# Context transposes move from TensorE to VectorE in the first stage of an attention and expert kernel

**Profile.** How to read it: one execution, slowest core, us unless ns; L and a number is a source line. 1 busy time by engine, 2 the same in 40 slices (tenths; PEclk the granted TensorE clock), 3 DMA queues, 4 the chain that set the end, 5 groups by cost and what they waited for, 6 DMA issues and landing times.

```text
span 6749.9 us, 117010 instructions
## 1 busy us (share of the span) xinstructions
PE 6562.7 (97%) x33628; PEld 5808.5 (86%) x33629; DVE 3518.2 (52%) x6639; ACT 2590.2 (38%) x4522; POOL 2087.1 (31%) x1999
## 2 busy tenths in 40 slices
PE   7989999999999899997999999999999999999999
PEld 6768888888888688886999999999999999999998
DVE  5657777777777643443444444444445444444443
ACT  3446666666666522221223232322223223332322
POOL 0010000100100023333445454444545545554553
PEclk9999999999999999998999999999999999999999
DMA  6442221222212233332545454555546545554553
GB/s 211 182 157 96 82 92 69 79 96 82 75 68 82 94 120 106 109 109 89 131 109 137 109 137 109 128 118 123 124 109 152 123 109 137 138 138 110 128 119 70
DMA packets 526342, 768.83 MB, mean 114 GB/s; under 512 B 217024, under 2 KB 352321, under 8 KB 526146
## 3 DMA queue, kind: packets, MB, share of 16 engines
q1 hardware_dynamic: 253218, 473.89, 20.7%
q0 software_dynamic: 110016, 292.17, 19.9%
q10 hardware_dynamic: 163040, 1.95, 1.4%
HBM read 527.10 MB, written 250.09 MB: 115 GB/s over the span
## 4 chain that ended last, share of the span: by engine, by line
PE 52%; DMA 0%; issue 0%; ACTq 0%; POOL 0%; DVE 0%; SPq 0%; ACT 0%; DVEq 0%; POOLq 0%
PE d_gate L61 6%; PE d_up L61 6%; PE d_gate L60 6%; PE d_gate L62 6%; PE d_up L62 6%; PE d_up L60 6%; PE d_yps L62 6%; PE d_yps L61 6%; PE d_yps L60 6%; PE d_hturn L1573 1%; DMA d_raw<-in_L_ffn_down_proj 0%; DMA out_rows<-d_y,d_slots 0%; ACTq L1496 0%; POOL d_x L1445 0%; DMA d_x<-x1n,d_rows 0%
## 5 line engine op out<-in xcount | busy, mean ns | idle before, releaser
L1445 POOL DMA_INDIRECT d_x<-x1n,d_rows x1088 | 1105.3, 1016 | 356.9 <-issue 346.6
L1455 POOL DMA_INDIRECT out_rows<-d_y,d_slots x272 | 478.5, 1759 | 1441.7 <-issue 890.1
L60 PE MATMUL d_gate<-d_w_hi,d_xT_hi 128*128 128x384 f32 x2176 | 759.2, 349 | 44.6 <-DVE d_xT_lo L67 43.6
L61 PE MATMUL d_gate<-d_w_lo,d_xT_hi 128*128 128x384 f32 x2176 | 738.8, 340 | 0.0
L61 PE MATMUL d_up<-d_w_lo,d_xT_hi 128*128 128x384 f32 x2176 | 736.5, 338 | 0.0
L62 PE MATMUL d_gate<-d_w_hi,d_xT_lo 128*128 128x384 f32 x2176 | 736.5, 338 | 0.0
L60 PE MATMUL d_up<-d_w_hi,d_xT_hi 128*128 128x384 f32 x2176 | 734.8, 338 | 0.0
L62 PE MATMUL d_up<-d_w_hi,d_xT_lo 128*128 128x384 f32 x2176 | 734.4, 338 | 0.0
L1504 ACT ACTIVATE d_xT_hi<-d_turned 128x512 fp32r<-128x512 f32 x544 | 313.9, 625 | 946.4 <-PE d_up L62 867.1
L60 PE MATMUL d_yps<-d_w_hi,d_hT_hi 128*128 128x512 f32 x1632 | 643.1, 394 | 2.1 <-DVE d_hT_lo L67 2.1
L62 PE MATMUL d_yps<-d_w_hi,d_hT_lo 128*128 128x512 f32 x1632 | 644.0, 395 | 0.0
(11 more groups left out here) (239 smaller groups left out, 14873.5 us busy)
## 6 DMA issues: line engine op xcount, KB each, us to landing
d_raw<-in_L_ffn_gate_proj SPq DMA_DIRECT2D x64, 768.0 KB, 5.6
d_raw<-in_L_ffn_up_proj SPq DMA_DIRECT2D x64, 768.0 KB, 6.3
d_raw<-in_L_ffn_down_proj SPq DMA_DIRECT2D x64, 768.0 KB
outT<-b_out SPq DMA_DIRECT2D x129, 256.0 KB, 2.1
c_raw<-outT SPq DMA_DIRECT2D x124, 256.0 KB, 5.1
b_qc_hi<-qcT_hi SPq DMA_DIRECT2D x32, 768.0 KB, 4.3
b_qc_lo<-qcT_lo SPq DMA_DIRECT2D x32, 768.0 KB, 5.8
d_tokens<-table ACTq DMA_DIRECT2D x1088, 0.5 KB
```

What stands on the lines that cost most here:

```text
L60: pe.matmul(out, lhsT_hi, rhs_hi, start=start, stop=False)
L61: pe.matmul(out, lhsT_hi, rhs_lo, start=False, stop=False)
L1445: pool.indirect_dma_start(xg[i % 2][:, n, :], None, x1n.rearrange("t (a d) -> (t a) d", a=QUARTERS), bass.IndirectOffsetOnAxis(rows[i][:, ...
L1455: pool.indirect_dma_start(out, bass.IndirectOffsetOnAxis(slots[i][:, 0:1].bitcast(U32), 0), y[i % 2][:], None, compute_op=ALU.add).then_in ...
```

**Starting point.**

| what | before |
|---|---|
| time, median of 3 (lowest, highest) | 6750.43 us (6749.1, 6751.09) |
| the profiled execution's own time, span | 6751.81 us, 6749.9 us |
| busy share over the span: PE, DVE, ACT, POOL | 97%, 52%, 38%, 31% |
| 160 to 240 us (first stage), busy of 80 us: PE, DVE, ACT | 76.61, 51.42, 35.41 us |
| the same: DMA share, traffic | 0.57, 211 GB/s |
| granted clock 40 to 80 us, 160 to 240 us | 0.91, 1.00 |
| VectorE 32x32 transposes of 128x1024 in the expert stage | 1244 ns each |

**Task.**

```python
x = x + xattn(layernorm(x), ctx, seg_id, ...)      # x, ctx: 8 x 512 x 1024, fp32
x = x + experts(layernorm(x), ...)                  # top 8 of 32

def xattn(q, kv, seg_id, ...):
    kv_c = kv @ W_kvc             # ctx, 1024 -> 256
    q_c = q @ W_dq                # normalised x, 1024 -> 384
    k_rope = rope(kv_c @ W_kr)    # 256 -> 64
    ...                           # per-head projections, masked softmax (8 keys back), W_o
```

**Patch.** The context goes first in a trip and x second, and the two raw buffers are exchanged. The context is no longer transposed by TensorE: its rows are loaded by quarters of 256 features (four transfers, the quarter picks the 32 partitions), so that VectorE's transposes of 32x32 blocks leave it turned in a new buffer, `ctx_turned`, with features in the order (quarter, chunk, row of block); W_kvc is loaded in the same order. ScalarE and VectorE split `ctx_turned` into high and low part in four pieces of 128x1024. The products of a trip are now in the order C0, C1 (context), X0, KR (rope keys), X1, X2, with the x transposes of the same trip behind C0 and behind C1. On VectorE the moments and the normalising of the next x stand behind X1 and the context's low parts. Loads and stores follow the new order, and the x load is two transfers instead of four. The diff, cut to its core:

```diff
 def compress(nc, x, ctx_in, itok, W_dq, W_kvc, W_kr, ident_in, cos_in, sin_in, keys_in, pads_in, qcT, kvcT, krT, masks,
              out, x1n, table):
     TPB, PB = 4, 3
-    NT = 2 * DC
+    NT = DC
+    FOURTH = DC // LT
     NM = QCC + KVCC + 1
-    CTX_FIRST, X_FIRST = 4, 5
+    X_FIRST = 4
+    C0, X0, KR, X1, X2 = 0, 2, 3, 4, 5
...
-        raw = [mem.sb("x_raw", [P, LT, D]), mem.sb("ctx_raw", [P, LT, D])]
+        raw = [mem.sb("ctx_raw", [P, LT, D]), mem.sb("x_raw", [P, LT, D])]
+        ctx_turned = mem.sb("ctx_turned", [P, DC, L])
...
-        wkvc_raw = raw[1][:, 0:KVC * DC // D, :].rearrange("p t d -> p (t d)").rearrange("p (c n) -> p c n", n=KVC)
+        wkvc_raw = away[:].rearrange("p t q -> p (t q)").rearrange("p (c n) -> p c n", n=KVC)
         wkr_raw = swapped[:, 0:KVCC * 2 * R].rearrange("p (c n) -> p c n", c=KVCC)
 
-        pieces = [([a[:, h * half_w:(h + 1) * half_w, :] for a in wdq], wdq_raw[h]) for h in range(2)]
-        pieces += [([a[:] for a in wkvc], wkvc_raw), ([a[:] for a in wkr], wkr_raw)]
-
-        ident_in_ok, consts_in, w_in = mem.sem("ident_in"), mem.sem("consts_in"), [mem.sem(f"{n}_in") for n in ("wdq0", "wdq1", "wkvc", "wkr")]
-        x_in, ctx_loaded = [mem.sem(f"x{t}_in") for t in range(LT)], mem.sem("ctx_in")
+        pieces = [([a[:] for a in wkvc], wkvc_raw)]
+        pieces += [([a[:, h * half_w:(h + 1) * half_w, :] for a in wdq], wdq_raw[h]) for h in range(2)]
+        pieces += [([a[:] for a in wkr], wkr_raw)]
...
             def load_x(start):
-                for t in range(LT):
-                    sp.dma_start(raw[0][:, t:t + 1, :], tokens(x, start + t * P, 1)).then_inc(x_in[t], 16)
-
+                for i in range(2):
+                    sp.dma_start(raw[1][:, 2 * i:2 * i + 2, :], tokens(x, start + 2 * i * P, 2)).then_inc(x_in[i], 16)
+
+            def load_ctx(start):
+                for a in range(QUARTERS):
+                    sp.dma_start(raw[0][a * BLOCK:(a + 1) * BLOCK, :, :].rearrange("i t (n j) -> i t n j", n=QUARTERS),
+                                 ctx_in[ds(start, L), :].rearrange("(t n i) (a j) -> a i t n j", n=QUARTERS, i=BLOCK, a=QUARTERS)[a]
+                                 ).then_inc(ctx_loaded, 16)
+
+            sp.dma_start(ident[:], ident_in).then_inc(ident_in_ok, 16)
+            load_ctx(0)
+            for a in range(QUARTERS):
+                sp.dma_start(wkvc_raw[a * BLOCK:(a + 1) * BLOCK, :, :],
+                             W_kvc.rearrange("(a c j) n -> a j c n", a=QUARTERS, j=BLOCK)[a]).then_inc(w_in[0], 16)
+            load_x(0)
             for h in range(2):
-                sp.dma_start(wdq_raw[h], W_dq.rearrange("(h c p) n -> h p c n", p=P, h=2)[h]).then_inc(w_in[h], 16)
-            sp.dma_start(ident[:], ident_in).then_inc(ident_in_ok, 16)
-            load_x(0)
-            sp.dma_start(wkvc_raw, W_kvc.rearrange("(c p) n -> p c n", p=P)).then_inc(w_in[2], 16)
+                sp.dma_start(wdq_raw[h], W_dq.rearrange("(h c p) n -> h p c n", p=P, h=2)[h]).then_inc(w_in[1 + h], 16)
             for half in range(2):
                 sp.dma_start(wkr_raw[:, :, half * R:(half + 1) * R],
                              W_kr.rearrange("(c p) n -> p c n", p=P)).then_inc(w_in[3], 16)
@@ -183,32 +196,30 @@
             sp.dma_start(sin[:], sin_in).then_inc(consts_in, 16)
             for free in (qc_free, out_free):
                 sp.sem_inc(free, 1)
-            sp.wait_ge(w_lo, 3)
-            sp.dma_start(raw[1][:], tokens(ctx_in, 0)).then_inc(ctx_loaded, 16)
-            sp.wait_ge(tp_ok, DC)
-            load_x(L)
 
             def trip(b, ahead):
                 nxt = sp.snap(b * L + L) if ahead == 2 else b * L + L
+
+                def store(done, dram, parts, sem):
+                    sp.wait_ge(prod_done, b * NM + done + PB)
+                    for s in range(2):
+                        sp.dma_start(dram[s][b], parts[s][:].bitcast(F32)).then_inc(sem, 16)
+
+                if ahead:
+                    sp.wait_ge(ctx_turned_ok, b * LT + LT)
+                    sp.sem_inc(carry, 1)
+                    load_ctx(nxt)
+                store(X0, kvcT, kvc, stored)
                 if ahead:
                     sp.wait_ge(tp_ok, b * NT + NT)
                     sp.sem_inc(carry, 1)
-                    sp.dma_start(raw[1][:], tokens(ctx_in, nxt)).then_inc(ctx_loaded, 16)
-
-                for done, dram, parts, sem in ((QCC, qcT, qc, qc_stored), (QCC + KVCC, kvcT, kvc, stored), (NM, krT, kr, stored)):
-                    if done == NM and ahead == 2:
-                        later = sp.snap(b * L + 2 * L)
-                        sp.wait_ge(tp_ok, b * NT + NT + DC)
-                        sp.sem_inc(carry, 1)
-                        load_x(later)
-                    if done == NM:
-                        sp.wait_ge(qc_stored, b * 32 + 32)
-                        sp.sem_inc(qc_free, 1)
-                    sp.wait_ge(prod_done, b * NM + done + PB)
-                    for s in range(2):
-                        sp.dma_start(dram[s][b], parts[s][:].bitcast(F32)).then_inc(sem, 16)
+                    load_x(nxt)
+                store(KR + 1, krT, kr, stored)
                 sp.wait_ge(stored, b * 64 + 64)
                 sp.sem_inc(out_free, 1)
+                store(NM, qcT, qc, qc_stored)
+                sp.wait_ge(qc_stored, b * 32 + 32)
+                sp.sem_inc(qc_free, 1)
 
             trips(sp, trip)
...
+            def turn(b):
+                for t in range(LT):
+                    act.wait_ge(ctx_turned_ok, b * LT + t + 1)
+                    act.activation(xT[0][0][:, :, t * P:(t + 1) * P], ctx_turned[:, :, t * P:(t + 1) * P],
+                                   ACT.Copy).then_inc(ctx_hi, 1)
...
             split(0)
+            turn(0)
             split(1)
-            deviation(0)
             split(2)
             split(3)
-            for n in range(DC):
-                evacuate(0, n)
+            deviation(0)
             act.wait_ge(ids_ok, 2)
 
             def trip(b, ahead):
                 def product(m, dst):
                     act.wait_ge(prod_ok, b * NM + m + 1)
-                    if m in (0, QCC):
-                        act.wait_ge(qc_free if m == 0 else out_free, b + 1)
+                    if m in (C0, X0):
+                        act.wait_ge(out_free if m == C0 else qc_free, b + 1)
                     act.activation(dst, prod[m % PB][:], ACT.Copy).then_inc(prod_hi, 1)
 
-                product(0, qc[0][:, 0, :])
-                for n in range(CTX_FIRST):
-                    evacuate(b, DC + n)
+                product(C0, kvc[0][:, 0, :])
+                for n in range(X_FIRST):
+                    evacuate(b, n)
                 distances(b)
-                product(1, qc[0][:, 1, :])
-                for n in range(CTX_FIRST, DC):
-                    evacuate(b, DC + n)
-                if ahead:
-                    deviation(b + 1)
-                product(2, qc[0][:, 2, :])
-                product(QCC, kvc[0][:, 0, :])
-                if ahead:
-                    for n in range(X_FIRST):
-                        evacuate(b + 1, n)
-                product(QCC + 1, kvc[0][:, 1, :])
-                if ahead:
-                    for n in range(X_FIRST, DC):
-                        evacuate(b + 1, n)
-                act.wait_ge(prod_ok, b * NM + NM)
-                rope_swap(act, swapped, prod[(NM - 1) % PB]).then_inc(swap_ok, 1)
+                product(C0 + 1, kvc[0][:, 1, :])
+                for n in range(X_FIRST, DC):
+                    evacuate(b, n)
+                product(X0, qc[0][:, 0, :])
+                act.wait_ge(prod_ok, b * NM + KR + 1)
+                rope_swap(act, swapped, prod[KR % PB]).then_inc(swap_ok, 1)
                 act.wait_ge(turned_ok, b + 1)
                 act.activation(kr[0][:], turned[:], ACT.Copy).then_inc(prod_hi, 1)
+                product(X1, qc[0][:, 1, :])
+                if ahead:
+                    turn(b + 1)
+                    deviation(b + 1)
+                product(X2, qc[0][:, 2, :])
...
             def transpose(b, n):
                 if n == 0:
                     pe.wait_ge(xn_ok, b * LT + LT)
-                if n == DC:
-                    pe.wait_ge(ctx_loaded, b * 16 + 16)
                 pe.wait_ge(tp_done, b * NT + n + 1)
                 for t in range(LT):
                     mm = pe.transpose(tp[n % TPB][:, t * P:(t + 1) * P],
-                                      raw[n // DC][:, t, (n % DC) * P:(n % DC + 1) * P], ident[:])
+                                      raw[1][:, t, n * P:(n + 1) * P], ident[:])
                 mm.then_inc(tp_ok, 1)
 
-            for n in range(DC):
-                transpose(0, n)
             def trip(b, ahead):
                 def product(m, w, rhs, cols, chunks):
                     pe.wait_ge(prod_done, b * NM + m + 1)
@@ -319,32 +326,27 @@
```

(159 more changed lines are left out.)

**Outcome.** Change in run time: +0.47%.

| | before | changed |
|---|---|---|
| median of the timed runs | 6750.74 us | 6782.14 us (6779.67 to 6783.5) |
| ratio, 95% interval | | 1.0047 (1.0035 to 1.0059) |
| span of the profiled execution | 6749.9 us | 6781.8 us |
| first matmul of the second stage | 370.96 us | 406.04 us |

What follows compares the result with a forecast made beforehand. A TensorE-VectorE cycle of about 40 us was to bound the first stage, losing 12 us over seven intervals; 38 + 280 + 29 = 347 us ended it as before, with a 3 us shorter tail: 6748 us, range 6737 to 6766.

Steps and rivals of the forecast that it cites:

- 32 transposes, 3.3 us, off TensorE: First stage, each trip: 32 transposes fewer on TensorE, 3.3 us, or 27 us over eight trips if nothing else waited.
- the bare cycle over VectorE: First stage, from transposes to transposes: terms summing to 39.2 us, against trips of 38.3 us before.
- VectorE's part between X1 and the x transposes: Each trip: evicting X1, subtracting four context parts, moments and normalising take about 15.5 us; TensorE has only 11 us beside it.
- about 2.4 us ahead of X0: Each trip, between the last x transposes and X0: evictions with no product to fill the gap, about 2.4 us.
- 3 to 4 us ahead of the x transposes: Each trip: waits put at 3 to 4 us each, named in the slower case as what lets the clock fall.
- The context's load: Each trip: it starts only after the qc store of the trip before, bringing the cycle from 39.2 to say 40 us.
- the strongest way to slower: Each trip: waits of 3 to 4 us let the granted clock fall, costing 2 to 3 us; slower had chance 0.20.
- The slower case as it was written: Whole kernel: 6768 us if the clock falls in each trip's waits; slower had chance 0.20.
- The first x transposes start at 38 us: Start of the first stage: VectorE's chain of 24 us from about 14 us ends near 38 us, with C0 then done.
- The last trip has no such wait: End of the first stage: the last trip takes 29 us from its transposes, without the wait.
- The hand-over to the next stage: Behind the first stage's last product: the tail is 3 us shorter, without the rope.

**Why the prediction was wrong: the waits it found let the clock fall, and the start was mis-sized.**

The forecast was 6748 us, no change within 0.2%, in a range of 6737 to 6766 us. The kernel took 6782.14 us against 6750.74 us, slower by 31.4 us.

The products of a trip are called C0 and C1 (context) and X0, X1 and X2 (x).

**The main cause is a chain on VectorE that leaves TensorE two waits of 2 to 3 us in every trip, behind which its granted clock falls.** The trip grew from 38.3 to 42.3 us, 28 us over seven trips. With the context loaded ahead and both waits filled by matmuls that nobody reads, the clock stayed at 1.00 and the trip took 39.1 us; with the load ahead alone it took 40.9 us. That filling is worth 14.7 us of time (11.1 us between the profiled executions). The late load is worth 6.7 us (11.9 by the same measure), and a start held back by W_dq 11.0 us (9.8); with all three undone the kernel took 6749.75 us, the time of before. So the change loses 32 us beside a swap of work that then comes out even.

Step by step:

- *The change takes 32 transposes, 3.3 us, off TensorE in each trip, but the bare cycle over VectorE is 39.2 us, longer than the trip of before.* Right. The cycle runs from the x transposes over C1, X0, the rope keys, X1, the eviction of X1, the context's low parts, the moments and the normalising back to the x transposes; with clock and load out of the way it measured 39.1 us. One of its terms was written larger than its rows: VectorE's part between X1 and the x transposes adds up to 1.4 + 4.6 + 8.9 = 14.9 us and was put at 15.5. The trace shows 15.4 us, from the end of X1 at 166.8 to the transposes at 182.19 us. The waits it forecast were there: about 2.4 us ahead of X0 (measured 2.13) and 3 to 4 us ahead of the x transposes (measured 3.16). Halving the moments, 2.4 us of VectorE's chain, brought the trip from 42.3 to 39.4 us.
- *The context's load, issued only after the store of qc, adds 0.8 us a trip.* Right. Loaded ahead, the time fell by 6.7 us, about 1 us a trip (the fastest execution's trips fell by 1.4 us, from 42.3 to 40.9). The load costs where TensorE waits for the context's low part ahead of C0: up to 3.1 us in the changed kernel, 0.9 us in every trip with the load ahead. VectorE's own wait for it is mostly slack: 28.8 us of it went in 80 to 320 us, and VectorE's waits on ScalarE for the x products and the rope rose from 3.2 to 29.1 us.
- *The clock falls in such waits only in the unlikely case, at 2 to 3 us a trip.* This is the step that failed. The mechanism was written down as the strongest way to slower, with the right rows, but put at nothing in the likeliest case. After a wait of 3.16 us, 16 transposes took 3.67 us instead of 1.91, and in four of the eight trips X0 took 7.1 to 7.2 us instead of 5.5 to 5.6. The granted clock was 0.94 over 80 to 320 us, against 1.00 before, where each trip had a wait of 1.3 us. The cost is 40.9 - 39.1 = 1.8 us a trip once the load is out of the way. The slower case as it was written, 6768 us, is still 14 us short of the measured time, and the next step is the larger part of that. The Trainium skill, "TensorE: Matmul & The Clock Gate", section "HAM oscillation — how this bites in real kernels", describes the same pattern for a loop that waits a few microseconds for a DMA in each turn: the clock drops in every turn, not once. The trace agrees: the drop came in every trip, behind the wait for the normalised x, behind the one ahead of X0, or both.
- *The first x transposes start at 38 us.* Failed: they start at 56.34 us. The sum of VectorE's work was right (the moments were ready at 36.2 us, and with the first normalising ahead of the splits of W_dq the transposes start at 39.45 us), but it took the splits of W_dq as work and not as a wait for a load. The loads in 1 KB packets came at 209 GB/s, where the first loads of the kernel before came at 325 GB/s, and W_dq, the weights of the x products, now behind them in the queue, shared the engines with GpSimd's stores of blank entries and zeros, which took 84.3% of their time from 28 to 41 us. It reached ScalarE at 45.9 us. The Trainium skill, "DMA: Bandwidth & Descriptors", section "Issuing engines are not separate DMA queues", says that transfers from the scalar, sync and gpsimd engines interleave on the same 16 engines; the trace agrees, with 84.3% of the engines' time for GpSimd's queue and 14.5% for the sync engine's in the same 13 us. What that cost in the end was less than the 18 us by which the first transposes were late, since W_dq also holds the first x product: 7.6 us came back with the normalising ahead in the changed kernel, 11.0 us with clock and load mended as well. How much the size of the packets, the 32 partitions that each transfer writes, and GpSimd's stores delay W_dq was not tried apart.
- *The last trip has no such wait and takes 29 us from its transposes.* A miss of 3 us: it measured 32 us, from 351.91 to 384.4 us, with half clock in its transposes and in X0.
- *The hand-over to the next stage is 3 us shorter without the rope at the end.* Right in kind, too large: the wait there fell from 23.61 to 21.69 us, 1.9 us.

Filling only the first of the two waits, with the load left late, gave next to nothing (6781.68 us, trips of 41.8 us), although it did bring the transposes back to 1.96 us. X0 was still slow in four of the eight trips, VectorE's wait for the context rose from 6.3 to 7.7 us a trip, and TensorE's wait ahead of C0 from 7.3 to 9.8 us in five trips. In a cycle where a slow clock, a late load and a second wait overlap, taking one away alone shows only what the others did not cover. Both waits filled with the load left late was not run.

**What to carry to other kernels.**

Work moved off the busiest engine is worth its time only if the engine that receives it does not close a cycle with it: sum the whole cycle, transposes to transposes, and not each engine's busy time. Here waits of 2 to 3 us in every trip, where there had been one of 1.3 us, cost TensorE clock on top of the wait; where new waits are of that size, put the clock in the likeliest case. At the start, sort every operation by the load that it waits for, and keep what heads the first products ahead of splits whose weights land late.

**What the runs showed of the hardware that was not expected.**

- Matmuls that nobody reads made the kernel faster: 19 of them in each trip, 4.3 us of TensorE's time in its two waits, took 14.7 us off a kernel of 6775 us.
- A wait of 2.13 us can be the one behind which the clock falls: ahead of X0 it did so in four of eight trips when the 3.2 us wait ahead of the transposes had been filled. With waits of 0.9, 0.7 and 0.3 us in a trip, and before the change with one of 1.3 us, it stayed at 1.00.
- The first loads ran at 209 GB/s in 1 KB packets to 32 partitions a transfer and at 325 GB/s in packets mostly of 1.5 and 4 KB to 128 partitions, with the engines over 90% busy and some thousands of packets under 512 B beside them in both. Which of the two differences makes the rate was not tried.
